# Message passing kernel: VectorE's order of products, marks and block steps in the group loop

## The diff under test

In the loop over the groups VectorE's y1 x e1 no longer waits for `ye` of its group's fourth tile but for `ye` of the third and the landing of the fourth tile's gather; the wait for the fourth `ye` stands ahead of the first product that reads it. The comparison of the next group's marks (`hot`) moves between the third and the fourth product, so the product of the marks (`weigh`) comes right after the add of the group before. The block steps are moved to other groups: a block is due one group earlier (LAG 11), `count`, `gather_up`, `invert`, `move`, `root`, `scale` and the store stand one or two groups later than before relative to it, and all of VectorE's block steps in the loop stand between `weigh` and y1 x e1. For the last early block `root` and `scale` follow ScalarE's last group, and `invert` and `move` follow VectorE's copy after the last add; it stays at 23 early blocks. Nothing else is changed.

```diff
@@ -75,12 +75,13 @@
 
 
 TURN = 4
-LAG = 12
-EARLY = GROUPS // TURN - LAG // TURN
+LAG = 11
+EARLY = (GROUPS - 2 - LAG) // TURN + 1
+SHIFT = -LAG % TURN
 
 
 def block_due(i):
-    if i % TURN == 0 and LAG <= i < GROUPS:
+    if (i - LAG) % TURN == 0 and LAG <= i < GROUPS - 1:
         return (i - LAG) // TURN
     return None
 
@@ -170,7 +171,7 @@
         ones = sb("ones", [GROUPS, P])
         starts = sb("starts", [1, PASSES])
         reached = sb("reached", [1, PASSES])
-        least = sb("least", [1, GROUPS])
+        least = sb("least", [1, GROUPS + TURN])
         below = sb("below", [1, GROUPS])
         counts = sb("counts", [1, 3])
         first_copy = sb("first_copy", [P, 2])
@@ -299,7 +300,8 @@
                       allow_small_or_imprecise_dtypes=True).then_inc(const_ready, 1)
             pool.iota(starts[:], [[WIN, PASSES]], base=0, channel_multiplier=0,
                       allow_small_or_imprecise_dtypes=True).then_inc(const_ready, 1)
-            pool.iota(least[:], [[P, GROUPS // TURN], [0, TURN]], base=P * (1 - LAG // TURN), channel_multiplier=0,
+            pool.iota(least[:], [[P, GROUPS // TURN + 1], [0, TURN]], base=P * (1 - (LAG + SHIFT) // TURN),
+                      channel_multiplier=0,
                       allow_small_or_imprecise_dtypes=True).then_inc(const_ready, 1)
             for k in range(PLANES):
                 pool.memset(sums[:, k, :], 0.0).then_inc(sums_zero, 1)
@@ -386,7 +388,7 @@
 
             dve.wait_ge(const_ready, 5)
             dve.tensor_scalar(reached[:], starts[:], span_p[0:1, :], None, ALU.is_le).then_inc(made, 1)
-            dve.tensor_tensor(below[:], least[:], base_b[0:1, :], ALU.is_gt).then_inc(made, 1)
+            dve.tensor_tensor(below[:], least[:, SHIFT:SHIFT + GROUPS], base_b[0:1, :], ALU.is_gt).then_inc(made, 1)
             dve.wait_ge(made, 7)
             dve.tensor_reduce(counts[:, 0:1], reached[:], AX.X, ALU.add).then_inc(made, 1)
             dve.tensor_reduce(counts[:, 1:2], below[:], AX.X, ALU.max).then_inc(made, 1)
@@ -706,10 +708,10 @@
 
         for i in range(SLOTS, GROUPS):
             load(i, i % SLOTS, False)
-            b = block_due(i - 11)
+            b = block_due(i - 13)
             if b is not None:
                 nodes.store(sp, b)
-        for b in range(EARLY - 2, EARLY):
+        for b in range((GROUPS - 1 - 13 - LAG) // TURN + 1, EARLY):
             nodes.store(sp, b)
         nodes.store_last(sp)
 
@@ -838,13 +840,14 @@
                 b = block_due(i - 1)
                 if b is not None:
                     pack(b, i - 1)
-                b = block_due(i - 3)
+                b = block_due(i - 5)
                 if b is not None:
                     nodes.root(act, b)
-                b = block_due(i - 5)
+                b = block_due(i - 7)
                 if b is not None:
                     nodes.scale(act, b)
                 scale_y(i, i % SLOTS, i % 2, False)
+            nodes.root(act, EARLY - 1)
             nodes.scale(act, EARLY - 1)
             act.wait_ge(s_added, GROUPS)
             nodes.pack_low(act)
@@ -887,7 +890,11 @@
         def parts(i, s, b, lo, hi, y1e_made):
 
             n = hi - lo
-            dve.wait_ge(ye_ready, (n0 + i) * TILES + hi)
+            if loaded:
+                dve.wait_ge(ye_ready, i * TILES + hi - 1)
+                dve.wait_ge(y_in[s][hi - 1], (i // SLOTS + 1) * 16)
+            else:
+                dve.wait_ge(ye_ready, (n0 + i) * TILES + hi)
             dve.tensor_tensor(y1e[:, b, lo:hi].rearrange("p t (d u) -> p t d u", d=DIMS),
                               y[:, s, lo:hi, MUL0:FEAT].rearrange("p t (d u) -> p t d u", d=DIMS),
                               e1_of(i, lo, n).unsqueeze(3).broadcast_to([P, n, DIMS, MUL1]),
@@ -902,26 +909,30 @@
             parts(i, s, b, lo, hi, y1e_made)
             total(b, lo, hi, y1e_made, dot_made, count)
 
-        def products(i, s, b, lo, hi, dot_made, count, prod_made):
+        def products(i, s, b, lo, hi, prod_made):
             n = hi - lo
             dve.wait_ge(w_made, n0 + i + 1)
-            w0, w1, w2, w3 = (w_ps[:, b, lo:hi, c:c + m] for c, m in (
-                (0, MUL0), (MUL0, MUL0), (2 * MUL0, MUL1), (2 * MUL0 + MUL1, MUL1)))
+            w0, w1, w2 = (w_ps[:, b, lo:hi, c:c + m] for c, m in ((0, MUL0), (MUL0, MUL0), (2 * MUL0, MUL1)))
             dve.tensor_tensor(prod[:, b, lo:hi, C_W1Y0:PRODUCTS], w1, y[:, s, lo:hi, 0:MUL0],
                               ALU.mult).then_inc(prod_made, 1)
+            if loaded:
+                dve.wait_ge(ye_ready, i * TILES + hi)
             dve.tensor_tensor(prod[:, b, lo:hi, C_W0Y0:C_W2Y1], w0, ye[:, b, lo:hi, 0:MUL0],
                               ALU.mult).then_inc(prod_made, 1)
             dve.tensor_tensor(prod[:, b, lo:hi, C_W2Y1:C_W3YE].rearrange("p t (d u) -> p t d u", d=DIMS),
                               w2.unsqueeze(2).broadcast_to([P, n, DIMS, MUL1]),
                               ye[:, b, lo:hi, MUL0:FEAT].rearrange("p t (d u) -> p t d u", d=DIMS),
                               ALU.mult).then_inc(prod_made, 1)
+
+        def product_dot(b, lo, hi, dot_made, count, prod_made):
             dve.wait_ge(dot_made, count)
-            dve.tensor_tensor(prod[:, b, lo:hi, C_W3YE:C_W1Y0], w3, dot[:, b, lo:hi],
-                              ALU.mult).then_inc(prod_made, 1)
+            dve.tensor_tensor(prod[:, b, lo:hi, C_W3YE:C_W1Y0], w_ps[:, b, lo:hi, 2 * MUL0 + MUL1:W_NUMEL],
+                              dot[:, b, lo:hi], ALU.mult).then_inc(prod_made, 1)
 
         def messages(i, s, b):
             dots(i, s, b, 0, TILES, y1e_ready, dot_ready, n0 + i + 1)
-            products(i, s, b, 0, TILES, dot_ready, n0 + i + 1, prod_ready)
+            products(i, s, b, 0, TILES, prod_ready)
+            product_dot(b, 0, TILES, dot_ready, n0 + i + 1, prod_ready)
 
         def add(i, b, first):
 
@@ -933,33 +944,36 @@
             dve.tensor_tensor(window, window, s_ps[:, b, 0:PLANES * WIN].rearrange("p (k n) -> p k n", k=PLANES),
                               ALU.add).then_inc(s_added, 1)
 
-        for i in range(SLOTS):
-            marks(i, i % 2, i < 2)
-            messages(i, i, i % 2)
-            if i >= 1:
-                add(i - 1, (i - 1) % 2, i == 1)
         if loaded:
-            for i in range(SLOTS, GROUPS - 1):
+            hot(0, 0, True)
+            for i in range(GROUPS - 1):
                 s, b = i % SLOTS, i % 2
-                hot(i, b, False)
+                weigh(i, b)
                 if block_due(i - 2) is not None:
                     nodes.add_input(dve, block_due(i - 2))
+                if block_due(i - 3) is not None:
+                    nodes.count(dve, block_due(i - 3))
                 if block_due(i - 4) is not None:
-                    nodes.invert(dve, block_due(i - 4))
-                weigh(i, b)
+                    nodes.gather_up(dve, block_due(i - 4))
+                if block_due(i - 6) is not None:
+                    nodes.invert(dve, block_due(i - 6))
+                    nodes.move(dve, block_due(i - 6))
+
                 parts(i, s, b, 0, TILES, y1e_ready)
-                if block_due(i - 2) is not None:
-                    nodes.count(dve, block_due(i - 2))
-                if block_due(i - 4) is not None:
-                    nodes.move(dve, block_due(i - 4))
                 total(b, 0, TILES, y1e_ready, dot_ready, i + 1)
-                products(i, s, b, 0, TILES, dot_ready, i + 1, prod_ready)
-                if block_due(i - 1) is not None:
-                    dve.wait_ge(nodes.o_made, block_due(i - 1) + 1)
-                add(i - 1, (i - 1) % 2, False)
-                if block_due(i - 2) is not None:
-                    nodes.gather_up(dve, block_due(i - 2))
+                products(i, s, b, 0, TILES, prod_ready)
+                hot(i + 1, (i + 1) % 2, i == 0)
+                product_dot(b, 0, TILES, dot_ready, i + 1, prod_ready)
+                if i >= 1:
+                    if block_due(i - 1) is not None:
+                        dve.wait_ge(nodes.o_made, block_due(i - 1) + 1)
+                    add(i - 1, (i - 1) % 2, i == 1)
         else:
+            for i in range(SLOTS):
+                marks(i, i % 2, i < 2)
+                messages(i, i, i % 2)
+                if i >= 1:
+                    add(i - 1, (i - 1) % 2, i == 1)
             with dve.Fori(SLOTS, TURNS_END - SLOTS, SLOTS) as first:
                 for s in range(SLOTS):
                     marks(first + s, s % 2, False)
@@ -971,19 +985,24 @@
                 add(i - 1, (i - 1) % 2, False)
 
         i, s, b = GROUPS - 1, SLOTS - 1, (GROUPS - 1) % 2
-        marks(i, b, False)
-        if loaded:
-            nodes.invert(dve, EARLY - 1)
-            nodes.move(dve, EARLY - 1)
+        if not loaded:
+            hot(i, b, False)
+        weigh(i, b)
         dots(i, s, b, 0, HEAD, head_y1e, head_dot, done + 1)
-        products(i, s, b, 0, HEAD, head_dot, done + 1, head_prod)
```

(9 more changed lines are left out.)

## The computation

```python
# y: rows of the projected node features, gathered by the source node of each edge
x0 = node_input[:, :MUL0]                       # MUL0, MUL1 = 64, 32
x1 = node_input[:, MUL0:].reshape(N, MUL1, 3)
h = relu(edge_length_embedded @ W_fc1 / sqrt(10)) * sqrt(2)
w = h @ W_fc2 / sqrt(100)
w0, w1, w2, w3 = (w[:, :64], w[:, 64:128], w[:, 128:160], w[:, 160:192])
l0, l1 = (x0 @ W_l1_0 * a / sqrt(64)), (einsum('nud,uw->nwd', x1, W_l1_1) * a / sqrt(32))
y0, y1 = l0[edge_src], l1[edge_src]             # 53125 edges, 3125 nodes
e0, e1 = edge_attr[:, :1], edge_attr[:, 1:4]
m0 = w0 * y0 * e0
m1 = (w1 * y0)[:, :, None] * e1[:, None, :]
m2 = (w2 * e0)[:, :, None] * y1
m3 = w3 * einsum('eud,ed->eu', y1, e1) / sqrt(3)
s0..s3 = segment_sum(m0..m3, edge_dst) / sqrt(16)
o0 = (s0 @ W_l2_00 + s3 @ W_l2_10) * a / sqrt(96)
o1 = (s1 by W_l2_01 + s2 by W_l2_11) * a / sqrt(96)
out = concat(si0 + 0.5 * o0, si1 + 0.5 * o1)    # si0, si1: x by W_si0, W_si1, times a
result = layernorm(x + out)                     # over the 160 features of a node
```

## Baseline

| | before |
|---|---|
| time, median of 3 runs | 576.23 us (574.28 to 576.48) |
| profiled execution, its own time | 577.13 us |
| its span | 575.5 us |
| TensorE matmul busy | 508.4 us (88%) |
| GpSimd busy | 424.7 us (74%) |
| VectorE busy | 403.7 us (70%) |
| ScalarE busy | 250.7 us (44%) |
| one gather on GpSimd, mean | 985 ns |
| granted clock of TensorE, 540 to 552 us | 1.00 |
| granted clock of TensorE, 556 to 558, 558 to 563 and 563 to 568 us | 0.50 each |

### One profiled run, no edit

One profiled execution on the slowest core, in us unless ns is written; L12 is line 12 of the kernel. 1 busy time (PEld: TensorE's weight loads), 2 busy tenths in 40 slices (PEclk: granted clock), 3 DMA queues, 4 the chain that ended last, 5 costly groups with the idle time before them and its releaser, 6 DMA issues.

```text
span 575.5 us, 9517 instructions
## 1 busy us (share of the span) xinstructions
PE 508.4 (88%) x3040; PEld 433.4 (75%) x3040; DVE 403.7 (70%) x1095; ACT 250.7 (44%) x648; POOL 424.7 (74%) x431
## 2 busy tenths in 40 slices
PE   7788989989998899988899979898899998999883
PEld 7476777778877678877677868787787886788782
DVE  4386677766777677767588668767777776877771
ACT  4243434534544434544353544444345344345430
POOL 9677777777777777777777777777777777777740
PEclk9699989979999899999899999999899898999985
DMA  9822222222222223223233232332232232333220
GB/s 296 314 67 69 68 68 73 68 72 75 73 69 71 74 68 78 75 69 73 72 74 74 73 75 67 74 75 69 71 77 69 72 74 68 77 73 76 70 51 17
DMA packets 31117, 47.01 MB, mean 82 GB/s; under 512 B 8418, under 2 KB 22370, under 8 KB 30922
## 3 DMA queue, kind: packets, MB, share of 16 engines
q0 software_dynamic: 19968, 34.11, 24.5%
q1 hardware_dynamic: 10228, 10.82, 5.9%
q10 hardware_dynamic: 864, 1.41, 0.7%
HBM read 42.20 MB, written 4.10 MB: 80 GB/s over the span
## 4 chain that ended last, share of the span: by engine, by line
PE 86%; issue 9%; DMA 2%; DVE 1%; POOL 0%; ACT 0%; SPq 0%; DVEq 0%; POOLq 0%
PE s_ps L753 40%; PE w_ps L744 23%; PE h_ps L735 16%; PE o_ps L449 1%; DMA y<-l_table,idx 1%; PE o_ps L443 1%; PE o_ps L456 1%; PE o_ps L454 1%; DMA l_table<-l_sb 1%; PE o_ps L445 1%; PE w_ps L315 1%; PE h_ps L327 0%; PE s_ps L327 0%; PE o_ps L327 0%; PE w_ps L329 0%
## 5 line engine op out<-in xcount | busy, mean ns | idle before, releaser
L724 POOL DMA_INDIRECT y<-l_table,idx x416 | 409.7, 985 | 129.5 <-issue 116.1
L753 PE MATMUL s_ps<-mark,prod 128*128 128x40 f32 (+1 forms) x1664 | 237.5, 301 | 50.2 <-issue 46.9
L753 PEld LDWEIGHTS s_ps<-mark,prod 128*128 128x128 f32 x1664 | 217.1, 196 | 66.3 <-issue 66.3
L823 ACT ACTIVATE ye<-y,attr 128x160 f32<-128x160 f32 x416 | 158.1, 419 | 103.5 <-DMA y<-l_table,idx 102.4
L744 PEld LDWEIGHTS w_ps<-w,h 100*128 100x128 f32 x832 | 145.3, 194 | 56.1 <-issue 56.1
L744 PE MATMUL w_ps<-w,h 100*128 100x192 f32 x832 | 155.8, 330 | 0.0
L891 DVE TENSOR_TENSOR y1e<-y,attr 128x384 f32<-128x384 f32 (+1 forms) x105 | 58.0, 553 | 109.2 <-ACT ye L823 108.9
L814 ACT ACTIVATE h<-h_ps 100x512 f32<-100x512 f32 x104 | 61.9, 595 | 129.7 <-PE h_ps L735 129.6
L735 PE MATMUL h_ps<-basis,w 128*100 128x512 f32 x208 | 114.2, 633 | 2.2 <-ACT h L814 1.5
L878 DVE TENSOR_TENSOR mark<-mark,attr 128x480 f32<-128x480 f32 x104 | 68.7, 661 | 2.0
L898 DVE TENSOR_REDUCE dot<-y1e 128x128 f32<-128x384 f32 (+1 forms) x105 | 61.5, 586 | 2.1
(11 more groups left out here) (88 smaller groups left out, 178.9 us busy)
## 6 DMA issues: line engine op xcount, KB each, us to landing
y<-l_table,idx POOLq DMA_INDIRECT x416, 2.6
xin<-xr SPq DMA_DIRECT2D x1, 2000.0 KB, 10.8
basis<-basis_t SPq DMA_DIRECT2D x100, 20.0 KB
l_table<-l_sb SPq DMA_DIRECT2D x6, 320.0 KB, 4.5
normed_out<-xin SPq DMA_DIRECT2D x23, 80.0 KB
xq<-xt ACTq DMA_DIRECT2D x3, 320.0 KB, 4.7
xq<-xt SPq DMA_DIRECT2D x3, 320.0 KB, 6.4
attr<-attr_in SPq DMA_DIRECT2D x1, 768.0 KB, 5.5
```

The lines of the kernel that those rows point to most:

```text
L724: pool.indirect_dma_start(y[:, s, t, :], None, table, bass.IndirectOffsetOnAxis(ap=idx[:, i * TILES + t:i * TILES + t + 1], axis=0)).then_ ...
L753: mm = pe.matmul(s_ps[:, b, plane * WIN:(plane + n) * WIN], prod[:, b, t, col:col + P], mark[:, b, t, 0:n, :].rearrange("p k w -> p (k w)" ...
L823: act.activation(ye[:, b, t, :], y[:, s, t, :], ACT.Copy, scale=attr[:, bass.ds(i * A_GROUP + t, 1)]).then_inc(ye_ready, 1)
```

## Timing with the edit

New time over old: 0.994, so faster.

The changed kernel takes 572.88 us (median of 20 runs, 567.85 to 575.59). The kernel before, in as many runs beside it, takes 576.51 us (572.96 to 584.84). The ratio is 0.994, 95% interval 0.9916 to 0.9963: 0.6% faster, some 3.4 us. The profiled execution's span is 571.1 us, 4.4 us less than that of before.

What follows compares the result with a forecast made beforehand. GpSimd's gathers were taken to bound the kernel, with nothing counted for the loop; in the tail -0.5 us for sooner products and +0.7 us for the later copy gave +0.2 us, hence 576.0 us, range 573.0 to 578.2.

Steps and rivals of the forecast that it cites:

- no change: Whole kernel: time stays about the same, predicted 576.0 us; chance of same 0.79.
- The gathers set the pace: Loop: GpSimd's gathers bound it, one every 1.29 us, 5.15 us a group, never waiting over 0.3 us for a buffer.
- The waits that were removed are worth nothing in the loop: Loop: of VectorE's 108.3 us of waits for ScalarE nothing was counted, as rows land no earlier when VectorE starts sooner.
- Nothing is won in the loop: Loop: no gain counted; no row ties the gathers' length to VectorE's order.
- the faster side: Whole kernel: the case that the change makes it faster, chance 0.14.
- The tail: After the loop: last products some 0.5 us sooner, matmuls needing the last early block's copy 0.7 us later, sum +0.2 us.
- The strongest way to a faster time: Tail: TensorE keeps 2.4 GHz, last sixteen sum matmuls take about half of 4.19 us, gathers perhaps delayed less; 572.5 us.

Runs made afterwards that it cites:

- e1: Not a run: the group's edge weights, an operand in SBUF that VectorE's y1 x e1 and the marks' product read.

## Looking back

### Why the prediction missed the gain

The kernel became 0.6% faster (ratio 0.994, interval 0.9916 to 0.9963; 576.51 to 572.88 us), where no change was held the likeliest, at 576.0 us, and the measured time lies 0.1 us below the low end of the range (573.0).

**The cause.** GpSimd's gathers follow one another without a pause and set the pace of the loop, and a gather is held up when an instruction of VectorE with two inputs from SBUF already runs at its start and is still running 0.13 us later: it then waits for that instruction's end. The new wait of y1 x e1, for the landing of the fourth tile in place of its scaling, moves VectorE's chain some 0.4 us forward against the gathers, and the marks' product, 0.65 us long, then less often runs over a gather's start: of the groups in which y1 x e1 had waited, it stretched a gather in 22 of 66 in place of 44 of 77. With this wait alone undone in the changed kernel the time was 579.65 us beside 578.06 of before (ratio 1.0019), the gain was gone, and the gathers were stretched by 18.1 us in place of 15.0. With the marks' product and y1 x e1 taking one input from PSUM, the stretches fell to 2.1 us, the kernel before fell to 562.42 us (ratio 0.9757), and the changed order was then worth 0.8 us (561.58).

**The gathers set the pace.** Said, and borne out: no gather waited over 0.3 us for a buffer before or after; in all eight traces the last gather started 519.0 us after the first, plus the stretches; and when the gathers' stretches were taken away, with VectorE's order and counts left alone, the time fell by 2.4% (562.42 us, ratio 0.9757).

**The waits that were removed are worth nothing in the loop.** Right as far as it goes: VectorE waited 108.3 us before and still 96 us after, and a shorter wait makes no row land sooner.

**Nothing is won in the loop, since no row ties the gathers' length to VectorE's order.** This step failed. The mean gather of 985 ns stood over a median of 946, 16.2 us in sum, nearly five times the measured gain, and the prediction mentioned it as a possibility of the faster side without asking which gathers were long. The timeline of the kernel before held the answer: gathers that start while a marks' product runs are long (1.07 us at 314.12, 1.26 us at 317.99), the others take 0.95. With the changed order in all but the last eight groups the ratio was 0.9937 (0.9905 to 0.997), the whole gain; in the last eight alone it was 0.9984 (0.9951 to 1.0018).

**The tail: 0.5 us less for the products, 0.7 us more for the copy behind the last early block's scale, 0.2 us more in sum.** Both terms were there. The second: from the start of the last add to the matmuls that need the copy it took 2.02 us (558.61 to 560.63); with the end as before and the same clock it took 0.96 us (557.56 to 558.52), so it cost 1.1 us, somewhat more than forecast. The first can be read where TensorE's clock stayed at 1.00 from some 20 us ahead of the last gather to the last sums: from the last gather's start to the last add it took 6.6 us in the two such traces with the old order in the last groups, 6.0 and 6.3 us in the two with the new one. The tail as a whole was 17.9 and 18.0 us against 18.4 and 19.3. It was the slower part of the change, as said, and small.

**The strongest way to a faster time, a clock of 2.4 GHz in the tail.** The profile after shows it: 2.22 us for the last sixteen sum matmuls at a granted clock of 1.00, in place of 4.19 us at 0.50. But it is not the cause of the measured gain. A kernel whose last eight groups were in the old order had 2.40 us there too, and with the new order only there the gain was a quarter of the whole at the middle of the interval (0.9951 to 1.0018). The clock fell close to the last gather or behind it in three of eight profiled executions, with the old order there and with the new one. The forecast's 572.5 us for this way came near the measured time, but that was luck: it was worked out from the clock. What it named last and gave no size, that the gathers might be delayed less often, is what happened. Whether the pause of TensorE brought the low clock stays open: with the pause filled by five matmuls the clock stayed up, but so it did elsewhere without them, and the ratio was 0.9965 (0.9931 to 0.9999).

**What is not settled.** The sum of the stretches differs from execution to execution. Three profiles with the old order in the loop show 16.2, 18.1 and 20.2 us (mean 18.2), two with the new one 15.0 and 13.3 (mean 14.2); the difference of 4.0 us fits the 3.4 us of the timed runs, but five executions do not prove the size. Nor is it settled when TensorE's clock falls near the end: the tail was some 3 us longer in the three of eight executions in which it did. With the wait undone the kernel was some 5 us slower than the changed one in the timed runs, more than the 3.1 us of stretches between the two profiles; whether a slow tail makes up the rest is not known. The moved comparison and the spread block steps were not timed one by one; with the wait undone they gave nothing together.

### What to carry to other kernels

Where an engine runs back to back and sets the pace, look at the spread of its own instructions' lengths first, and lay the long ones beside what the other engines ran at their start; the mean over the median, times the count, is a term of the sum. Beside a stream of gathers on GpSimd, prefer VectorE instructions with one operand in PSUM, or place those with two SBUF inputs so that none is running when a gather starts; one that starts just behind the gather's start cost nothing here. A change that only moves waits of an engine off the path can still shift the phase in which it meets the engine that is on it.

### What the runs showed of the hardware

- An indirect gather of GpSimd takes 0.946 us and follows the last one by 0.30 us. If a VectorE instruction with two inputs from SBUF already runs at its start and still runs 0.13 us later, the gather is longer by the part of that instruction that lies behind this moment: 1.26 us where the instruction ended 0.44 us in. In the kernel before this added 16.2 us, 3% of the 535 us from the first gather's start to the last one's.
- The order of the two starts decides. Over eight traces such an instruction that started at least 0.05 us ahead of the gather and ran past 0.16 us stretched it in 438 of 438 cases; one that started 0.02 to 0.25 us behind the gather's start did so in none of 256.
- The marks' product with one of its inputs in PSUM held up no gather (0.94 us with the instruction ending 0.50 us in) and took as long itself: 651 ns in place of 661.
- In three of the eight profiled executions TensorE's granted clock fell to 0.50 between 13 us ahead of the last gather and the end of the last sums. From the last gather's start to the end of the span they took 21.1 to 22.4 us, the other five 17.9 to 19.7.
